# A decoder layer on eight cores: the last group and the tail after it, reordered and split in halves

### Which function is being tuned?

```python
# mixer: 8 groups of 1024 channels, 16 heads of 64 each
u = layernorm(x)
h = u * rsqrt(mean(u * u) + EPS) * norm_w
gate, hBC, dt = split(h @ in_proj_w.T)
hid, B, C = split(silu(causal_conv(hBC, conv_w, conv_b)))
y = among_own(C, B, hid, dt) + from_old(C, B, hid, dt) + Dp * hid
yg = y * silu(gate)
yg = yg * rsqrt(mean(yg ** 2, over the group) + EPS) * gnorm_w
x1 = x + u + yg @ out_proj_w.T                       # sum over all groups

# context: both sides rounded to 8 bits
q = lambda v, s, z: (clip(round(v / s + z), 0, 255) - z) * s
x2 = x1 + q(layernorm(x1)) @ q(ctx)

# feed-forward: the base product, and the LoRA part of the best expert
n = layernorm(x2)
e = argmax(n @ gate_w.T + expert_bias)
out = x2 + n @ W_up.T + (n @ lora_A[e].T) @ lora_B[e].T
```

### Which lines change?

ScalarE's tanh of the last group's gate, and VectorE's product with it, come one slot earlier. TensorE runs the first four heads' own products of the last group after the last turn of hidden channels, and the other four ahead of the first turn of `yg`. The sum of squares of the last group is one matmul over three columns (two halves and EPS), added up by a reduction. The last addition to `osum`, the joining matmul, the first statistics, the affine step, the rounding and the turning of the levels are each done in two halves. The column sums of the context move behind the join, and their scaling moves from VectorE to ScalarE. The row sums of the weights are added up on GpSimd during group 6; TensorE has one product each left in the tail. The row correction `rsum` goes into `acc_w` (as a bias, after the statistics) and no longer into `acc`; the second half of `acc` alone is spread by a matmul. `rstd_spread` runs one quarter of the feed-forward product earlier. Of the warm-up matmuls at the start, 46 become 40, 6 and 6, the last two sets behind waits for VectorE; three new sets of 12, 2 and 14 stand in the tail. `ln1` moves behind the low parts of `h`.

```diff
-FIRST_WARM_UP = 46
+FIRST_WARM_UP = (40, 6, 6)
...
+TAIL_WARM_UP = (12, 2, 14)
...
+            def weight_sums(k):
+
+                if k == 1:
+                    pool.wait_ge(ffn_in, 48)
+                else:
+                    pool.wait_ge(*pool_sums.until(f"z{k - 1}"))
+                for name, to, w in (("up", up_sum, wup), ("z", z_sum, wz)):
+                    so_far = w[:, 0, :] if k == 1 else to[:]
+                    pool_sums.did(nc.gpsimd.tensor_tensor(to[:], so_far, w[:, k, :], ALU.add), f"{name}{k}")
+
             def residual():
...
                     own_differences(g)
+                if g == LAST - 1 and i > 1:
+                    weight_sums(i - 1)
...
             def squares(g):
+                scale = GCH ** -0.5 if g == LAST else 1.0
...
                     act.wait_ge(yg_made, g + 1 + j)
...
-                    nc.scalar.activation(ysq[:, c], yg[:, c], ACT.Square, accum_out=ssq[:, j:j + 1]
+                    nc.scalar.activation(ysq[:, c], yg[:, c], ACT.Square, scale=scale, accum_out=ssq[:, j:j + 1]
...
                     tanh_conv(i, k)
-                if i == (4 if g == LAST else 3) and has(g) and g:
+                if i == 3 and 0 < g < LAST:
...
                     decay(g)
+                if i == 3 and g == LAST:
+                    tanh_gate(g)
...
                     tanh_gate(0)
...
-            act.wait_ge(*vec_tail.until("stats0"))
-            act_tail.did(nc.scalar.copy(acc[:], ps_p[0][0:OWN, :]), "acc")
+            for j, bank in enumerate((ps_p[0], ps_s)):
+                act.wait_ge(*vec_tail.until(f"stats0{j}"))
+                act_tail.did(nc.scalar.copy(acc[:, j * HALF:(j + 1) * HALF], bank[0:OWN, 0:HALF]), f"acc{j}")
+            act.wait_ge(*pe_tail.until("col"))
+            act_tail.did(nc.scalar.activation(col[:], ps_p[1][0:OWN, :], ACT.Copy, scale=s12[0:OWN, 1:2]), "col")
...
-            act_tail.did(nc.scalar.activation(n_t[:], ps_p[0][0:OWN, :], ACT.Relu, scale=aff[:, 0:1],
-                                              bias=aff[:, 1:2]), "affine")
-            act.wait_ge(*pe_tail.until("lvl1_turned"))
-            act_tail.did(nc.scalar.activation(lvl1_t[:].rearrange("d k t -> d (k t)"), ps_t[0][:, 0:KT * OWN],
-                                              ACT.Identity, bias=unround[:, 0:1]), "lvl1_kept")
+            for j, bank in enumerate((ps_p[0], ps_s)):
+                c = slice(j * HALF, (j + 1) * HALF)
+                act_tail.did(nc.scalar.activation(n_t[:, c], bank[0:OWN, 0:HALF], ACT.Relu, scale=aff[:, 0:1],
+                                                  bias=aff[:, 1:2]), f"affine{j}")
+            for j in range(2):
+                act.wait_ge(*pe_tail.until(f"lvl1_turned{j}"))
+                act_tail.did(nc.scalar.activation(lvl1_t[:, 2 * j:2 * j + 2].rearrange("d k t -> d (k t)"),
+                                                  ps_t[j][:, 0:2 * OWN], ACT.Identity, bias=unround[:, 0:1]),
+                             f"lvl1_kept{j}")
             act.wait_ge(*pe_tail.until("acc_turned"))
             act_tail.did(nc.scalar.copy(n_tt[:].rearrange("d k t -> d (k t)"), ps_t[0][:, 0:KT * OWN]), "nt_kept")
             act.wait_ge(*pe_tail.until("acc_spread"))
-            act_tail.did(nc.scalar.copy(acc_w[:], ps_p[1][:, 0:HALF]), "acc_w")
+            act.wait_ge(*vec_tail.until("rsum"))
+            act_tail.did(nc.scalar.activation(acc_w[OWN:P, :], ps_p[1][OWN:P, 0:HALF], ACT.Identity,
+                                              bias=rsum[OWN:P, 0:1]), "acc_w1")
+            act.wait_ge(*vec_tail.until("acc"))
+            act_tail.did(nc.scalar.activation(acc_w[0:OWN, :], acc[:, 0:HALF], ACT.Identity, bias=rsum[0:OWN, 0:1]),
+                         "acc_w0")
             act.wait_ge(*pe_tail.until("up_sums"))
             act_tail.did(nc.scalar.copy(lb[LORA:LORA + 1, :], ps_o[LORA:LORA + 1, :]), "up_sums")
...
             pe.wait_ge(*pool_pre.until("ident_bf"))
-            keep_warm(ps_g, FIRST_WARM_UP)
+            keep_warm(ps_g, FIRST_WARM_UP[0])
+            pe.wait_ge(*vec_pre.until("stats0"))
+            keep_warm(ps_g, FIRST_WARM_UP[1])
+            pe.wait_ge(*vec_pre.until("ms1"))
+            keep_warm(ps_g, FIRST_WARM_UP[2])
...
                 pe.wait_ge(ssq_made, g + halves)
                 pe.wait_ge(ysum_made, g + halves)
-                for j in range(halves):
-                    ins = nc.tensor.matmul(ps_d[:, 0:1], pair[:], ssq[:, j:j + 1], start=(j == 0),
-                                           stop=(j == halves - 1))
-                ins.then_inc(ss_summed, 1)
+                n = 3 if g == LAST else 1
+                if n > 1:
+                    pe.wait_ge(*scales.until("eps"))
+                nc.tensor.matmul(ps_d[:, 0:n], pair[:], ssq[:, 0:n], start=True, stop=True).then_inc(ss_summed, 1)
...
                 pe_tail.did(ins, "col")
...
-            def sum_up(k):
-
-                return nc.tensor.matmul(ps_o[0:OWN, :], one_row[:, 0:OWN], wup[:, k, :], start=(k == 0),
-                                        stop=(k == KT - 1))
-
-            def sum_small():
-                pe.wait_ge(ffn_in, 48)
-                for k in range(KT):
-                    ins = nc.tensor.matmul(ps_d[:, P:P + NZ], one_row[:, 0:P], wz[:, k, :], start=(k == 0),
-                                           stop=(k == KT - 1))
-                pe_tail.did(ins, "w_sums")
+            def sum_weights():
+                pe.wait_ge(*pool_sums.until("z3"))
+                pe_tail.did(nc.tensor.matmul(ps_d[:, P:P + NZ], one_row[:, 0:P], z_sum[:], start=True, stop=True),
+                            "w_sums")
+                pe_tail.did(nc.tensor.matmul(ps_o[0:OWN, :], one_row[:, 0:OWN], up_sum[:], start=True, stop=True),
+                            "up_sums")
...
                         turn_duo(c, 3, DUO3)
                     if c == LAST:
-                        turn_last_y(0)
+                        among_own(LAST, range(HB // 2))
                         from_old(LAST, (1,))
                         among_own(LAST, range(HB // 2, HB))
+                        turn_last_y(0)
                         project_out(LAST, range(1))
                         turn_last_y(1)
-                        project_out(LAST, range(1, 2))
-                        project_out(LAST, range(2, 3))
+                        project_out(LAST, range(1, 3))
                         sum_squares(LAST)
                         project_out(LAST, range(3, 4))
-                        column_sums()
...
                         from_old(g, (0,))
-                        among_own(g, range(HB // 2))
...
-            pe.wait_ge(out_added, GROUPS)
-            pe_tail.did(nc.tensor.matmul(ps_p[0][0:OWN, :], pair[:, 0:OWN], osum[:], start=True, stop=True), "joined")
-
-            sum_small()
-            for k in range(KT - 1):
-                sum_up(k)
-            pe.wait_ge(*vec_tail.until("lvl1"))
-            for k in range(KT):
-                ins = nc.tensor.transpose(ps_t[0][:, k * OWN:(k + 1) * OWN], n_t[:, k * P:(k + 1) * P],
-                                          ident[0:OWN, 0:OWN])
-            pe_tail.did(ins, "lvl1_turned")
-            pe.wait_ge(*act_tail.until("lvl1_kept"))
-            for k in range(KT):
-                ins = nc.tensor.matmul(ps_t[1][0:OWN, 0:1], lvl1_t[:, k, :], ones_bf[:, 0:1], start=(k == 0),
-                                       stop=(k == KT - 1))
-            pe_tail.did(ins, "row")
-            for k in range(KT):
-                ins = nc.tensor.matmul(ps_g[0:OWN, :], lvl1_t[:, k, :], lvl2[:, k, :], start=(k == 0),
-                                       stop=(k == KT - 1))
+            for j, bank in enumerate((ps_p[0], ps_s)):
+                pe.wait_ge(out_added, GROUPS + j)
+                pe_tail.did(nc.tensor.matmul(bank[0:OWN, 0:HALF], pair[:, 0:OWN], osum[:, j * HALF:(j + 1) * HALF],
+                                             start=True, stop=True), f"joined{j}")
+
+            column_sums()
+            sum_weights()
+            keep_warm(ps_g, TAIL_WARM_UP[0])
+            for j in range(2):
+                if j:
+                    keep_warm(ps_g, TAIL_WARM_UP[1])
+                pe.wait_ge(*vec_tail.until(f"lvl1{j}"))
+                for k in (2 * j, 2 * j + 1):
+                    ins = nc.tensor.transpose(ps_t[j][:, (k % 2) * OWN:(k % 2 + 1) * OWN], n_t[:, k * P:(k + 1) * P],
+                                              ident[0:OWN, 0:OWN])
+                pe_tail.did(ins, f"lvl1_turned{j}")
+            for j in range(2):
+                pe.wait_ge(*act_tail.until(f"lvl1_kept{j}"))
+                for k in (2 * j, 2 * j + 1):
+                    for b in range(2):
+                        row = nc.tensor.matmul(ps_p[0][b * OWN:(b + 1) * OWN, 0:1], lvl1_t[:, k, :], ones_bf[:, 0:1],
+                                               start=(k == 0), stop=(k == KT - 1))
+                if j:
+                    pe_tail.did(row, "row")
```

(104 more changed lines are left out.)

### What does the profiler show before the change?

The page is one execution under the profiler, slowest core; times in us unless marked ns, Lnnn a source line. Parts: engine busy times, 40 slices in busy tenths (PEclk is TensorE's granted clock), DMA queues, the critical chain, the costliest instruction groups (busy, mean ns, idle before and its releaser), DMA issues.

```text
span 252.0 us, 5437 instructions; the slowest of 8 cores (250.5 to 252.0 us)
## 1 busy us (share of the span) xinstructions
PE 241.4 (96%) x1937; PEld 179.8 (71%) x1937; DVE 199.9 (79%) x515; ACT 135.6 (54%) x284; POOL 136.7 (54%) x139
## 2 busy tenths in 40 slices
PE   4899999999999999999999999999999999997994
PEld 4686987959686958876895869595878589643432
DVE  1778999898789895998599769979697959977372
ACT  2486877456445964478347744774466534631030
POOL 6549557493847287446737483828553774440100
PEclk9999999999999999999999999999999999999999
DMA  6999999999999999779999999599957270043000
GB/s 113 305 317 308 315 339 282 337 321 319 329 346 292 318 320 321 223 228 280 309 283 292 329 330 293 166 271 322 302 175 252 77 256 4 0 144 109 0 0 21
DMA packets 17931, 60.16 MB, mean 239 GB/s; under 512 B 2513, under 2 KB 2898, under 8 KB 17650
## 3 DMA queue, kind: packets, MB, share of 16 engines
q1 hardware_dynamic: 17392, 59.26, 74.6%
q10 hardware_dynamic: 514, 0.57, 1.2%
HBM read 59.66 MB, written 0.16 MB: 237 GB/s over the span
## 4 chain that ended last, share of the span: by engine, by line
PE 85%; DVE 8%; DMA 2%; ACT 2%; issue 1%; POOL 0%; DVEq 0%
PE ps_p L756 13%; PE ps_p L758 12%; PE ps_p L757 12%; PE ps_g L911 11%; PE ps_o L953 10%; PE ps_t L869 6%; PE ps_s L887 4%; PE ps_d L899 3%; DVE cacc L1165 3%; PE ps_p L799 2%; DMA xt<-in_x_win 2%; PE ps_t L846 2%; PE ps_o L968 1%; PE ps_t L921 1%; PE ps_g L953 1%
## 5 line engine op out<-in xcount | busy, mean ns | idle before, releaser
L473 POOL TENSOR_TENSOR w_lo<-hid_raw,w_hi 128x512 fp32r<-128x512 f32 x64 | 80.9, 1287 | 72.2 <-ACT w_hi L558 72.1
L1165 DVE SCALAR_TENSOR_TENSOR cacc<-ps_p,small,cacc 128x255 f32<-128x255 f32 (+2 forms) x240 | 92.3, 453 | 27.4 <-ACT cacc L588 26.6
L756 PE MATMUL ps_p<-h_hi,w_hi 128*128 128x256 f32 x288 | 85.0, 295 | 0.6 <-POOL w_lo L473 0.6
L758 PE MATMUL ps_p<-h_lo,w_hi 128*128 128x256 f32 x288 | 81.4, 283 | 0.0
L757 PE MATMUL ps_p<-h_hi,w_lo 128*128 128x256 f32 x288 | 81.3, 282 | 0.0
L588 ACT ACTIVATE cacc<-ps_p,small 128x256 f32<-128x256 f32 x80 | 39.2, 541 | 37.3 <-PE ps_p L758 37.2
L756 PEld LDWEIGHTS ps_p<-h_hi,w_hi 128*128 128x128 f32 x288 | 55.0, 191 | 2.3 <-DVE c_t L1179 0.8
L757 PEld LDWEIGHTS ps_p<-h_hi,w_lo 128*128 128x128 f32 x288 | 55.1, 191 | 0.0
L758 PEld LDWEIGHTS ps_p<-h_lo,w_hi 128*128 128x128 f32 x288 | 54.9, 191 | 0.0
L596 ACT ACTIVATE ps_p<-cacc 128x512 f32<-128x512 f32 (+1 forms) x40 | 22.8, 569 | 46.0 <-DVE cacc L1165 46.0
L558 ACT ACTIVATE w_hi<-hid_raw 128x512 fp32r<-128x512 f32 x64 | 36.7, 625 | 0.0
(11 more groups left out here) (197 smaller groups left out, 275.7 us busy)
## 6 DMA issues: line engine op xcount, KB each, us to landing
hid_raw<-in_w_hid SPq DMA_DIRECT2D x32, 512.0 KB, 11.6
gate_raw<-in_w_gate SPq DMA_DIRECT2D x32, 512.0 KB, 8.7
wo_raw<-in_w_out SPq DMA_DIRECT2D x32, 512.0 KB, 7.0
bc_raw<-in_w_bc SPq DMA_DIRECT2D x7, 512.0 KB, 10.9
rows<-acs_rows SPq DMA_DIRECT2D x14, 128.0 KB, 10.9
ctx_raw<-in_ctx SPq DMA_DIRECT2D x1, 1024.0 KB, 17.8
wup<-in_w_up SPq DMA_DIRECT2D x1, 1024.0 KB, 12.7
bc_raw<-in_w_bc SPq DMA_DIRECT2D x2, 256.0 KB, 9.0
```

Of the source, the lines that this page charges most:

```text
L473: nc.gpsimd.tensor_tensor(w_lo[:, n % WRING, :], raw_of(n)[0], w_hi[:, n % WRING, :].bitcast(F32), ALU.subtract).then_inc(w_lo_made, 1)
L756: nc.tensor.matmul(dst, hi, h_hi[:, k, :], start=first, stop=False)
L758: return nc.tensor.matmul(dst, hi, h_lo[:, k, :], start=False, stop=last)
L1165: nc.vector.scalar_tensor_tensor(out=dst, in0=seen, scalar=conv_all[:, g, c, TAPS - 1 - j:TAPS - j], in1=dst, op0=ALU.mult, op1=ALU.add).t ...
```

### How fast was the old version?

| What | Value |
|---|---|
| time, median of 3 runs | 254.65 us (254.25 to 256.18) |
| time of the profiled execution | 253.76 us |
| span of the profiled execution, slowest core | 252.0 us |
| spans of the 8 cores | 250.5 to 252.0 us |
| TensorE busy | 241.4 us, 96% of the span |
| VectorE / ScalarE / GpSimd busy | 199.9 / 135.6 / 136.7 us |
| granted TensorE clock in all 40 slices of the page | 9 tenths or more of full speed |
| chain that ended last, by engine | PE 85%, DVE 8%, DMA 2%, ACT 2% |

### Faster or slower?

Change in run time: -1.0%.

On one chip the changed kernel took 253.12 us (median of 9 runs, 252.87 to 253.64) and the kernel before 256.00 us (median, lowest 254.25); the ratio is 0.9895, with a 95% interval of 0.9859 to 0.9932. On another chip, in a later comparison, it took 254.94 us (median of 12 runs) against 257.48 us, with a ratio of 0.9918 (0.9878 to 0.9959). The kernel is faster by 0.8 to 1.05%, some 2.1 to 2.7 us.

The account below looks back on a forecast made before the run. TensorE was taken to bound the kernel up to the last slot, then, from about 226 us, a chain of short operations across engines. Savings of 1.1, 0.65, 0.6 and 0.35 us sum to 2.7 us: 251.9 us, range 250.6 to 253.6 us.

Parts of the forecast that it names:

- Last slot: From about 226 us: early gate and sooner last turn, through both halves, bring the last output product 1.1 us sooner.
- the gate's product of 0.68 us: Last slot, VectorE: stands between the last SiLU and the first old part; moves to a time when VectorE is idle.
- the last turn of hidden channels: Last slot, TensorE: stands behind the own products; with the change it starts about 0.3 us sooner.
- Last sum to first statistics: Tail: 2.61 us in series; in halves the join starts earlier and first statistics run under the second join, 0.65 us less.
- Affine to context product: Tail: affine, rounding, turning and context product overlap in halves, weight sums no longer ahead of the turn; 0.6 us less.
- Behind the second norm: Tail: TensorE busy throughout; half of the spread goes and `rstd` is spread sooner, 0.35 us less.
- half of the spread: From the second norm on: half of the 0.65 us spread goes, part of the 0.35 us less.
- `rstd` sooner: From the second norm on: `rstd` is spread sooner, part of the 0.35 us less.
- The start: Kernel start: the added warm-up sets lie in a gap that ends with VectorE's scaled input; counted as nothing.
- The strongest rival: Tail, 241 to 248 us: without weight sums TensorE's clock falls to 1.2 GHz, about 258.4 us; slower by over 1%: 0.06.
- GpSimd's sums: GpSimd: the new sums of the weights lie in idle time; counted as nothing.

### Why was the prediction right in its time and wrong in its parts?

The forecast was 251.9 us, faster by over 1% with a chance of 0.55. Measured were 253.12 us and a ratio of 0.9895 (0.9859 to 0.9932). Direction and range held. The sum behind it did not: it put 2.7 us into the last slot and the tail and nothing into the start, and these gave 1.45 us. That the time fits is in part luck: 254.65 us less 1.45 us is 253.2 us, which the range just holds, and the ratio is past 1% on this chip (its interval reaches to both sides of 1%) but not on another, where it was 0.9918. The other 0.5% of the ratio has no shown cause: it is the start, or the scatter of the kernel before, whose nine times on this chip lay between 254.25 and 257.35 us but for one of 286.75 us.

The main cause of the measured gain is the shorter end of the kernel, last slot and tail together: 1.45 us. From the last projection to the last result all eight cores took 27.8 us before and 26.3 us after. With only the warm-up matmuls at the start put back to one set, the kernel was still 0.56% and, on another chip, 0.51% faster than before (ratios 0.9944 and 0.9949, each known to about 0.4%): 1.3 to 1.4 us, about the part of that end. Inside the tail the moved weight sums are needed: with the sums put back on TensorE and every half kept, that stretch was 27.9 us, all of the gain gone, and the context product ended 8.11 us behind the last sum's start, against 6.54 us in the changed kernel. In that run the column sums, 0.86 us, stood behind the join as in the changed kernel, so what the halves give with the weight sums on TensorE and the column sums ahead of the join stays open; and the moved sums without the halves were not tried.

Point by point:

- *Last slot, 1.1 us forecast, 0.46 us measured.* The first step that failed: the gate's product of 0.68 us was taken to be on the path since it stood on VectorE right ahead of the first old part. It filled a wait. VectorE's work on the old part, for which TensorE's product had to be there, started 1.06 us behind the previous group's output product before and after, and with the gate moved early but the old order of the products, the stretch was 9.57 us, against 9.76 us before; the shorter sum of squares (0.22 us) accounts for that. The second step that failed: the last turn of hidden channels was to start 0.3 us sooner with the own products out of its way. It started 0.98 us behind that output product before and 0.94 us after. The own products had run beside the old part's 64-row pieces (1.03 us for both in the chain before, 1.01 us for the old part alone after), and moved away they stand alone on the chain for 0.61 us. The new order gives 0.27 us in all.
- *Last sum to first statistics, 0.65 us forecast, 0.56 us measured.* Right, somewhat too large.
- *Affine to context product, 0.6 us forecast, 0.66 us measured.* Right.
- *Behind the second norm, 0.35 us less forecast, 0.23 us more measured.* The step that failed: that half of the spread goes. Two products of 64 columns that write opposite halves of the partitions took 0.58 us in the chain, one of them 0.57 us. They ran side by side. The Trainium skill, in "TensorEngine Tiling (Array Packing)", Key Properties, says that different tiles can load weights and multiply in parallel; the trace agrees, by these two numbers. And `rstd` sooner saved nothing here, as TensorE went on from one product to the next without a gap: it only cut the up product into three pieces (2.11 us in place of 1.96 us) and left the expert's turn 0.17 us of the chain in place of 0.08 us. With both put back, the stretch from the context product to the last result went from 5.72 to 5.48 us.
- *The start, nothing forecast.* This was wrong in its mechanism. The sets of warm-up matmuls were taken to lie in a gap that ends with VectorE's scaled input, so that their place does not matter. But when the input was late, the granted clock fell behind that gap: with one set, a core idle for 1.48 us ahead of its first turns ran at 0.50 (1.2 GHz) until about 17 us and began its projections 2.7 us late. With the input held back to 6.5 to 6.7 us, four of four cores with three sets began them 7.2 to 7.6 us behind the first statistics, and four of four with one set 8.6 to 9.8 us; over the profiles of all kernels, with first statistics at 6.0 to 7.3 us, the clock stayed up on 21 of 21 cores with three sets and fell on 7 of 9 with one. From 8.5 us on it fell with three sets too. How much of the measured time this is stays open: on one chip the changed kernel had a ratio of 0.9918 and its copy with a single set 0.9949, a difference of 0.8 us whose intervals overlap and which the means of all their times (255.42 and 255.54 us) do not show; the three sets alone in the kernel before gave 0.998 (0.9946 to 1.0015).
- *The strongest rival, a clock that falls in the tail (258.4 us),* did not come: the granted clock was 1.00 from 241 to 248 us. Whether the three sets in the tail are needed for that was not tried; with the weight sums back on TensorE and no such sets it was 1.00 too, but there the sums kept TensorE working from 238.44 to 243.03 us.

GpSimd's sums cost nothing that can be seen: 208.4 us from the first to the last projection on seven of eight cores, as before. The 208.9 us of the eighth need not be theirs, as the kernel before with only its start changed had 209.1 to 209.7 us on three cores.

### What carries over to other kernels?

An operation that stands right ahead of another on the same engine is on the path only if nothing else ends as late there: look at what the next one would have waited for, before its whole duration is counted as a gain. Products that use half of TensorE's columns or rows may already run beside a neighbour, as two 64-column products did here (0.58 us for both, 0.57 us for one), so read the pair's time, not each one's, before one is removed or moved. And where cores start on an input that lands at different times, time the warm-up for the late core, since the slowest core is the time: the second set here waited for the input's first use and came too late for an input at 8.5 us. A longer first set, which waits for no input, was not tried.

### What was not expected of the hardware?

The clock fell behind idle times of about 1 us, and their length did not settle it: on a core idle for 0.98 us behind 46 warm-up matmuls (first statistics at 6.5 us, one set) the granted clock was 0.89 from 10 to 12 us, 0.50 from 12 to 14 us and 0.76 from 14 to 16 us. Another core of the same kernel, idle for 2.35 us, had 0.67, 0.50, 0.50 and 0.63 from 10 to 18 us. But with `x` loaded as usual and one set, the clock fell on a core idle for 0.83 us and stayed at 1.00 on others idle for 0.82 and 1.01 us; what decides between them is not shown. The windows show 1.00 and 0.50 (2.4 and 1.2 GHz), and values between them only where the clock changes. And the input's arrival is itself a source of scatter: in one profile the first statistics began between 4.2 and 6.3 us on the eight cores.
